# Counting the low digit of the sources: sign rows of ScalarE in place of one-hot rows

## The edit

ScalarE writes all 7 low rows of the sources in a slot, each with one Sign operation: -1 where the element's number is below the digit, +1 from the digit on (the bias is 0.5 - digit). VectorE writes no low row for sources any more: 14 high rows and 7 low rows of the destinations are left. Bank 4 then holds, for each high digit and each b, the number of sources with low digit up to b less the number above b. Behind the loop VectorE halves that and subtracts neighbours; the first element is the sum of the first and the last.

```diff
-SPLIT = 5
...
-                dist = tb("dist", [P, SPLIT, 256], bf16)
+                half_c = tb("half_c", [P, 1]); ranks = tb("ranks", [R, 2, 256])
...
-                            A.mul(low[:, s, :], dig[:, 1, bass.ds(i * BODY + s * HS, HS)], -1.0)
-                            act.drain()
-                            for t in range(SPLIT):
-                                A.activation(dist[:, t, :], iota_b[:, :], ACT.Abs, bias=low[:, s, t:t + 1], scale=1.0)
+                            A.activation(low[:, s, :], dig[:, 1, bass.ds(i * BODY + s * HS, HS)], ACT.Identity, bias=half_c[:, 0:1], scale=-1.0)
                             act.drain()
                             if not first:
                                 act.wait_ge(counted, 2 * i + s - 1)
-                            A.activation(lo[:, s, 0, 0:SPLIT, :], dist[:, :, :], ACT.Relu, bias=onesP[:, 0:1], scale=-1.0).then_inc(oh_low, 1)
+                            for t in range(HS):
+                                ins = A.activation(lo[:, s, 0, t, :], iota_b[:, :], ACT.Sign, bias=low[:, s, t:t + 1], scale=1.0)
+                            ins.then_inc(oh_low, 1)
...
+                    v.memset(half_c[:, :], 0.5)
...
-                                    if j == 1 or t >= SPLIT:
+                                    if j == 1:
                                         ins = v.tensor_scalar(lo[:, s, j, t, :], iota_b[:, :], dig[:, 2 * j + 1, bass.ds(g, 1)], None, ALU.is_equal)
...
-                    for j in range(2):
-                        ins = v.tensor_copy(hist[:, j, :], bank[4 + j][0:R, :])
-                    ins.then_inc(hist_ok, 1)
+                    v.tensor_scalar(ranks[:, :, :], bank[4][0:R, :].rearrange("r (k b) -> r k b", k=2), 0.5, None, ALU.mult)
+                    v.tensor_copy(hist[:, 1, :], bank[5][0:R, :])
+                    v.drain()
+                    of_src = hist[:, 0, :].rearrange("r (k b) -> r k b", k=2)
+                    v.tensor_tensor(of_src[:, :, 1:256], ranks[:, :, 1:256], ranks[:, :, 0:255], ALU.subtract)
+                    v.tensor_tensor(of_src[:, :, 0:1], ranks[:, :, 0:1], ranks[:, :, 255:256], ALU.add)
+                    v.drain()
+                    v.sem_inc(hist_ok, 1)
```

## What the kernel has to compute

```python
deg = jnp.maximum(jax.ops.segment_sum(jnp.ones(dst.shape), dst, num_segments=50000), 1.0)
deg_isqrt = deg ** (-0.5)                                   # layer 0
# layer 1, with s and r the sources and destinations, each with all nodes appended
deg_s = jax.ops.segment_sum(ones, s, num_segments=n)        # count as a source + 1
deg_r = jax.ops.segment_sum(ones, r, num_segments=n)        # count as a destination + 1
xn = x * rsqrt(maximum(deg_s, 1.0))
```

## Where the time went without the edit

| | |
|---|---|
| time, median of 3 runs | 4823.96 us |
| the profiled execution | 4808.98 us, span 4807.4 us |
| busy over the whole span | PE 76%, VectorE (DVE) 68%, ScalarE (ACT) 44%, GpSimd (POOL) 63% |
| busy from 100 to 160 us, within the loop | PE 45.62 us, VectorE 60.00 us, ScalarE 49.89 to 49.91 us of 60 us |
| granted TensorE clock from 100 to 160 us | 1.00 |

### One profiled run, no edit

How to read it: one execution, slowest core, us unless ns; L and a number is a source line. 1 busy time by engine, 2 the same in 40 slices (tenths; PEclk the granted TensorE clock), 3 DMA queues, 4 the chain that set the end, 5 groups by cost and what they waited for, 6 DMA issues and landing times. The chain is left out here.

```text
span 4807.4 us, 85194 instructions
## 1 busy us (share of the span) xinstructions
PE 3653.8 (76%) x26294; PEld 3292.7 (68%) x26294; DVE 3254.7 (68%) x8760; ACT 2101.0 (44%) x5222; POOL 3019.3 (63%) x3506
## 2 busy tenths in 40 slices
PE   5720667758887999999288888746888688868888
PEld 5720667757777788887266666546888688868888
DVE  8977677857777677777699999883444344435554
ACT  6836344434444556555266666571222122212222
POOL 0002777747774777776377777347777577757775
PEclk9965787779888999999699999878898798988989
DMA  9014688757775666654232322375666466646665
GB/s 220 20 26 110 155 182 189 187 118 161 158 160 127 144 142 145 143 142 113 39 64 58 62 60 58 82 172 122 136 134 137 101 136 137 139 101 136 133 135 115
DMA packets 1660172, 588.61 MB, mean 122 GB/s; under 512 B 1563751, under 2 KB 1590182, under 8 KB 1659498
## 3 DMA queue, kind: packets, MB, share of 16 engines
q1 hardware_dynamic: 941766, 305.00, 28.1%
q10 hardware_dynamic: 635716, 195.73, 17.4%
q0 software_dynamic: 82272, 82.81, 8.8%
HBM read 387.27 MB, written 209.21 MB: 124 GB/s over the span
## 5 line engine op out<-in xcount | busy, mean ns | idle before, releaser
L2006 POOL DMA_INDIRECT early<-node_g,src_w x1173 | 1110.0, 946 | 427.5 <-issue 356.6
L2223 POOL DMA_INDIRECT early<-node_g,src_w x782 | 758.0, 969 | 295.5 <-issue 248.2
L2690 POOL TENSOR_SCALAR faS<-node_id,edge_id 128x128 f32<-128x128 f32 x560 | 373.3, 685 | 168.5 <-POOLq L1290 93.6
L1122 POOL DMA_INDIRECT fscat<-node_g,early x392 | 371.5, 948 | 165.1 <-issue 116.6
L2267 PE MATMUL bank<-l0S,l0msg 128*128 128x128 f32 x1568 | 282.5, 363 | 151.4 <-issue 59.7
L1223 ACT ACTIVATE fslz<-bank 128x264 f32<-128x264 f32 x784 | 304.3, 392 | 201.5 <-PE bank L1174 152.1
L2267 PEld LDWEIGHTS bank<-l0S,l0msg 128*128 128x128 f32 x1568 | 272.6, 274 | 158.2 <-issue 109.1
L2582 PEld LDWEIGHTS bank<-early,faS 128*128 128x128 f32 x1568 | 302.2, 196 | 93.6 <-issue 53.1
L2582 PE MATMUL bank<-early,faS 128*128 128x256 f32 x1568 | 365.2, 391 | 0.0
L1276 DVE TENSOR_TENSOR fslz<-fslz,bank 128x1848 f32<-128x1848 f32 x112 | 232.8, 2079 | 149.5 <-ACT fslz L1223 142.3
L2788 DVE SCALAR_TENSOR_TENSOR faagg<-bank,early,famine 128x64 f32<-128x64 f32 x1568 | 306.2, 274 | 20.3 <-issue 13.0
(11 more groups left out here) (415 smaller groups left out, 10059.0 us busy)
## 6 DMA issues: line engine op xcount, KB each, us to landing
edge_h<-early SPq DMA_DIRECT2D x280, 224.0 KB
node_g<-amax ACTq DMA_DIRECT2D x224, 224.0 KB
early<-edge_h SPq DMA_DIRECT2D x168, 256.0 KB
early<-node_g,src_w POOLq DMA_INDIRECT x1955
l0msg<-edge_a ACTq DMA_DIRECT2D x56, 256.0 KB
l0msg<-edge_h SPq DMA_DIRECT2D x56, 256.0 KB
l1msg<-edge_h SPq DMA_DIRECT2D x56, 256.0 KB
early<-dst_rows SPq DMA_DIRECT2D x56, 256.0 KB
```

Source lines behind the costliest of these rows:

```text
L1122: pool.indirect_dma_start(out=cat[:, s, t, lo:lo + F], out_offset=None, in_=node_g, in_offset=bass.IndirectOffsetOnAxis(ap=src_i[:, col], ...
L2006: pool.indirect_dma_start(out=ring[:, n % RING, t, :], out_offset=None, in_=table_in, in_offset=bass.IndirectOffsetOnAxis(ap=src_w[:, n * ...
L2223: pool.indirect_dma_start(out=ring[:, n % RING, t, :], out_offset=None, in_=table_in, in_offset=bass.IndirectOffsetOnAxis(ap=src_w[:, n * ...
L2690: ins = g.tensor_scalar(S[:, s, k, :], node_id[:, :], edge_id[:, at:at + 1], None, ALU.is_equal)
```

## Timing with the edit

The kernel needs nearly the same time, 0.45% less.

The changed kernel takes 4794.72 us (median of 5 runs, 4792.54 to 4795.3), the kernel before 4821.25 us over 5 runs (4816.03 to 4824.52). The ratio is 0.9955, with a 95% interval of 0.9944 to 0.9966: 16 to 27 us faster. The profiled execution took 4794.26 us.

The account below looks back on a forecast made before the run. VectorE was taken to set the counting loop's pace: 21 us saved over 56 slots less 1 us more behind the loop gives 20 us less, 4824 - 20 = 4804 us, between 4796 and 4811 us.

Parts of the forecast that it names:

- The price of a row: Counting loop: one VectorE row costs 4.28/23 = 0.186 us of pace; two rows fewer save 0.37 us a slot, 21 us over 56.
- ScalarE keeps up: Counting loop: without the wide Relu but with two more 256-wide operations, ScalarE needs 3.15 us a slot, below VectorE's 3.91 us.
- Work behind the loop: Behind the loop, VectorE's two bank copies become scaling, copy and difference, plus a narrow operation and two drains: 1 us more.
- The way to the other side: Counting loop: ScalarE reloads tables twice a slot, 1.28 us each; slot 5.75 us, kernel near 4907 us; slower by over 0.2%: 0.04.

## Looking back

### Why the prediction was right

**The main cause.** The kernel is faster because VectorE, which sets the pace of the counting loop of the preparation, writes 21 rows a slot instead of 23: a slot went from 4.28 to 3.89 us, 22 us over 56 slots. (A slot is one pass over 7 columns of edges, and a row is one VectorE instruction that marks one digit of a column.) When two rows that nobody reads were given back to VectorE in the changed kernel, the slot was 4.28 us and the time 4818.48 us, that of the kernel before (ratio 1.0003, 0.9994 to 1.0012). When only those two rows were left out of the kernel before, the slot was 3.90 us and the time 4797.13 us.

**The price of a row.** The prediction took the pace, 4.28 us divided by 23 rows, and not the mean duration of a row. That gave 0.37 us a slot; it was 0.39, because the rows taken away are 256 wide and cost 0.195 us each, and the 196-wide ones 0.18 us (in the trace a wide row and two narrow ones follow each other every 0.56 us). The difference is 1 us in all.

**ScalarE keeps up.** The prediction gave ScalarE 3.15 us of work a slot, under VectorE's 3.91. ScalarE was idle 45.5/56 = 0.81 us a slot, which leaves 3.89 - 0.81 = 3.08 us, and a Sign cost what an Abs cost (495 ns against 496). Its real need is nearer 3.2 us: with three more Signs a slot it became the pace, at 4.4 us a slot and 4827.7 us in all, and 4.4 us less three Signs of 0.40 us is 3.2 us. Some 0.15 us of the idle time (153.95 to 154.10 us in that run) stays in its stream even when it waits for nobody. And it is Sign that makes the room: with all seven source rows on ScalarE as one-hot rows in two steps, the slot was about 5.0 us and the kernel took 4857.64 us, slower than before by a ratio of 1.0080 (1.0063 to 1.0097).

**Work behind the loop.** The prediction said 1 us for the halving and the differences; 0.87 us was measured.

**The way to the other side.** The prediction feared that Sign and Identity don't share an activation table. The changed kernel loads a table once before the loop and once behind it, like the kernel before. With two loads a slot forced by a Sqrt and an Exp of one element each, a slot took 6.1 us and the kernel 4916.01 us; the prediction had put this case at 5.75 us and 4907 us, without those two operations, which take 0.3 us of ScalarE's stream. The Trainium skill, ScalarE: Activation LUTs, "Table sets: the hidden batching unit", says that cheap functions lie in every set of tables; among these it names relu, copy, identity and abs, and not Sign. The trace shows Sign together with Identity in all 56 slots without a load between them.

**The size.** The prediction summed to 20 us less and 4804 us, between 4796 and 4811 us. The sum by the traces' own durations is 22 - 0.9 = 21 us, and the preparation itself shows it: from VectorE's first row of the loop to TensorE's first matmul behind the preparation 280.4 us became 259.9 us, and 259.2 us in a second profiled execution of the changed kernel. With the two unread rows given back it was 280.3 us. The measured 4794.72 us nevertheless lies 1.3 us below the range, though the saving forecast is within the measured 16 to 27 us. A part of that is the starting point: the prediction subtracted from 4824 us, a median of three runs of the kernel before, which over all comparisons came to 4817 to 4821 us, with single executions from 4811 to 4824 us. The rest is what the medians differ by above 21 us, 26.5 us at first and 23.0 us in a second comparison. In the traces it doesn't come from the preparation. The stages behind it, which the change leaves alone, took 4497.2 us in the profiled execution of the kernel before, 4501.3 and 4502.6 us in those of the changed kernel, 4499.1 us with the two rows given back and 4509.3 us with the two rows left out of the kernel before. A scatter of 12 us there is enough for it, but that it is nothing else isn't shown. Between the profiled executions of the kernel before and the changed kernel the lead was 19.0 us at the end of the preparation and 14.9 us at the end of the span, so these stages show no gain that would add to it. The first matmul of the last layer starts 17.4 us earlier (4307.5 and 4290.1 us), the last one 14.9 us earlier (4790.8 and 4775.9 us).

**A better version.** After the change VectorE bounds the slot at 3.89 us, ScalarE needs about 3.2 and TensorE 3.26. One destination row a slot more for ScalarE, as a Sign row into a third bank, brought nothing that shows in the time as long as two small operations made the biases that set the thresholds (slots of 3.75 and 3.81 us, ScalarE last, 4793.87 us). With one operation for all biases, the slot was 3.70 us and the kernel took 4786.72 us, ratio to the kernel before 0.9938 (0.9925 to 0.9952). Giving two of VectorE's rows to GpSimd, which is idle in this loop, made it 4801.56 us.

### What to carry to other kernels

Where engines fill a double buffer together, divide the period by the last engine's instructions to get the price of one, and work out each other engine's need before moving work: the gain ends where the next one becomes the last, and there a small operation of 0.2 us decides. A threshold row (Sign) that is summed first and differenced once behind the loop does with one ScalarE operation what a one-hot row does with two. An idle engine is not free: GpSimd took 0.5 us a slot from VectorE for two rows worth 0.39 us.

### What was not expected of the hardware

- In one of two profiled executions of the changed kernel, the one shown with the result, the recorded duration of VectorE's rows grows along the loop while their spacing stays: the low rows below take 0.29 us near 58 us and 0.47 us near 245 us, yet a low row and its two high rows take 0.56 us at both places (58.38 to 58.94 and 245.02 to 245.58). In the other execution of the same kernel a low row near 245 us takes 0.27 us, at nearly the same spacing (245.28 to 245.83), and the two executions took the same time (4794.26 and 4794.51 us). So the group's mean, 373 ns in one and 269 ns in the other, says nothing of the kernel's pace. Why the durations grew in one execution stays open. A mean of one is not a price.

```profile
58.38 0.29 DVE L333 TENSOR_SCALAR lo<-iota_b,alpha 128x256 bf16<-128x256 bf16 x1
...
58.94 0.29 DVE L333 TENSOR_SCALAR lo<-iota_b,alpha 128x256 bf16<-128x256 bf16 x1
...
245.02 0.47 DVE L333 TENSOR_SCALAR lo<-iota_b,alpha 128x256 bf16<-128x256 bf16 x1
...
245.58 0.48 DVE L333 TENSOR_SCALAR lo<-iota_b,alpha 128x256 bf16<-128x256 bf16 x1
```

The other execution:

```profile
245.28 0.27 DVE L333 TENSOR_SCALAR lo<-iota_b,alpha 128x256 bf16<-128x256 bf16 x1
...
245.83 0.27 DVE L333 TENSOR_SCALAR lo<-iota_b,alpha 128x256 bf16<-128x256 bf16 x1
```

- With low rows of VectorE 128 wide instead of 256, a row cost only 0.03 us less of 0.195.
- A load of ScalarE's table took 1.28 us, and the next operation began 0.01 to 0.02 us behind it.
